# A real-input transform inside a decoder layer: the highest frequency in the slot of the constant one, and the softmax sums scaled on ScalarE

## What was changed

The highest frequency moves to slot 0, which held the constant term. The transformed rows are layer-normed, so their constant term is zero, and slot 256 now holds the sine of frequency 0, which is zero as well. The extra products, copies and subtractions for the highest frequency go. Beside that the softmax sums `den` are scaled on ScalarE and no longer on VectorE.

```diff
-    fwd[:, NF] = nyq
+    fwd[:, 0] = nyq
-    inv[NF] = nyq
+    inv[0] = nyq
 # TensorE, correlations, per t of 2
-                                pe.matmul(st.low[:, t, :], st.pw[:, a, k, rows], inv[:, b, k, :],
-                                          start=(m == 0 and k == 0), stop=False)
-                        for a in range(2):
-                            mm = pe.matmul(st.low[:, t, :], st.nyq[0:1, a, rows], nyq_fix[0:1, :],
-                                           start=False, stop=(a == 1))
+                                mm = pe.matmul(st.low[:, t, :], st.pw[:, a, k, rows], inv[:, b, k, :],
+                                               start=(m == 0 and k == 0), stop=(m == 2 and k == 1))
 # ScalarE
-                    act.wait_ge(st.squared, BK * cf + BK)
-                    act.activation(st.nyq[0:1, 0, :], st.sq[0:1, 2, :], ACT.Copy, scale=2.0 ** SH_POW)
...
+                    act.wait_ge(st.exped, 2 * QT * (cf + 1))
+                    act.activation(st.den[:, :], st.den[:, :], ACT.Copy,
+                                   scale=2.0 ** (SH_Y + SH_G)).then_inc(st.inverted, 1)
                     act.wait_ge(st.scaled, cf + 1)
                     act.activation(st.xsc[:, 0, :, :], st.raw[:, :, :], ACT.Copy).then_inc(st.c_hi, 1)
 # VectorE
-                    dve.scalar_tensor_tensor(st.nyq[0:1, 1, :], st.sq[0:1, 2, :], 2.0 ** SH_POW, st.nyq[0:1, 0, :],
-                                             ALU.mult, ALU.subtract)
...
-                    dve.wait_ge(sw.parts, 4 * cb + 1)
-                    dve.tensor_tensor(sw.y[:, 0:2, :], sw.ac, sw.bd, ALU.add).then_inc(sw.parts, 1)
-                    dve.wait_ge(sw.parts, 4 * cb + 3)
-
-                    dve.tensor_copy(sw.y[0:1, 0, :], sw.ac[0:1, 0, :]).then_inc(sw.mixed, 1)
-                    dve.tensor_tensor(sw.y[:, 2:4, :], sw.bc, sw.ad, ALU.subtract).then_inc(sw.parts, 1)
-                    dve.wait_ge(sw.parts, 4 * cb + 4)
-                    dve.tensor_copy(sw.y[0:1, 2, :], sw.bd[0:1, 0, :]).then_inc(sw.mixed, 1)
+                    dve.wait_ge(sw.parts, 2 * cb + 1)
+                    dve.tensor_tensor(sw.y[:, 0:2, :], sw.ac, sw.bd, ALU.add).then_inc(sw.mixed, 1)
+                    dve.wait_ge(sw.parts, 2 * cb + 2)
+                    dve.tensor_tensor(sw.y[:, 2:4, :], sw.bc, sw.ad, ALU.subtract).then_inc(sw.mixed, 1)
...
-                    dve.wait_ge(st.exped, 2 * QT * (cf + 1))
-                    dve.tensor_scalar(st.den[:, :], st.den[:, :], 2.0 ** (SH_Y + SH_G), None,
-                                      ALU.mult).then_inc(st.inverted, 1)
                     dve.wait_ge(st.inverted, 2 * cf + 1)
                     dve.reciprocal(st.rden[:, :], st.den[:, :]).then_inc(st.inverted, 1)
```

More of the change, by code:

```diff
@@ L71, in transform_tables @@
         both.append(np.stack([hi, lo]).reshape(2, KT, P, D).transpose(2, 0, 1, 3))
-    nyq_fix = ((nyq - 1.0) * 2.0 ** SH_G).astype(np.float16).reshape(1, D)
-    return [np.ascontiguousarray(m) for m in both] + [nyq_fix]
+    return [np.ascontiguousarray(m) for m in both]
 class Core:
@@ L141, in mixing_phase @@
                     for k in range(2))
-        nyq_fix = sb("nyq_fix", [1, D], F16)
         stats, mv = sb("mix_stats", [P, 2 * QT, 6]), sb("mix_mean_var", [P, 2 * QT, 2])
@@ L165, in stream @@
             st.pw = st.ys[:, :, 0:2, :]
-            st.nyq = sb(f"nyq{u}", [1, 2, QC], F16)
             st.corr = sb(f"corr{u}", [P, QT, D + 2])
@@ L248, in _ @@
             sp.dma_start(inv[:, :, :, :], d["inv"]).then_inc(s_inv, 16)
-            sp.dma_start(nyq_fix[:, :], d["nyq_fix"]).then_inc(s_inv, 16)
             sp.dma_start(x1[:, 2 * QT:, :], xv[:, 2 * QT:, :]).then_inc(s_x, 16)
@@ L348, in half @@
                     if is_turn(n, 1):
-                        pe.wait_ge(s_inv, 32)
+                        pe.wait_ge(s_inv, 16)
                     pe.wait_ge(st.pw_hi, cf + 1)
@@ L1604 @@
     arrays = {name: np.ascontiguousarray(inputs[name]) for name in _INS}
-    arrays["fwd"], arrays["inv"], arrays["nyq_fix"] = transform_tables()
+    arrays["fwd"], arrays["inv"] = transform_tables()
     arrays["shift_k"] = np.ascontiguousarray(4 * (np.arange(P, dtype=np.int32) % PACK)).reshape(P, 1)
```

## What the kernel has to compute

```python
x = x + autocorrelation(layernorm(x))      # x: 32 x 64 x 512, float32
x = x + cross_attention(layernorm(x), ctx, bias, mask, Wq, Wk, Wv, Wo)
x = x + ffn(layernorm(x), ...4-bit weights...)

def autocorrelation(x):                    # each row of 512 by itself
    f = rfft(x)
    corr = irfft(f * conj(f), n=512)
    weights, delay = top_k(corr, 6)
    w = softmax(weights)
    return sum_k w[k] * x[(n + delay[k]) % 512]
```

## The kernel as it stood

| | before |
|---|---|
| median of 3 runs (lowest, highest) | 2138.44 us (2135.74, 2141.55) |
| profiled execution, its own time | 2138.91 us |
| its span | 2137.1 us |
| busy: PE, DVE, ACT, POOL | 2055.1, 1295.2, 729.1, 267.0 us |
| PE busy in 60 to 100 and 100 to 140 us | 34.25 and 36.64 of 40 us |
| DVE busy in the same stretches | 37.76 and 37.57 of 40 us |
| PE busy in 300 to 340 us (attention) | 40.00 of 40 us |
| granted TensorE clock, 20 to 60 / 60 to 140 / 140 to 180 / 180 to 220 / 220 to 260 us | 0.79 / 1.00 / 0.91 / 0.97 / 0.91 |

### Its profile

The page is one execution under the profiler, slowest core; times in us unless marked ns, Lnnn a source line. Parts: engine busy times, 40 slices in busy tenths (PEclk is TensorE's granted clock), DMA queues, the critical chain, the costliest instruction groups (busy, mean ns, idle before and its releaser), DMA issues. The chain is left out here.

```text
span 2137.1 us, 40221 instructions
## 1 busy us (share of the span) xinstructions
PE 2055.1 (96%) x17648; PEld 1175.1 (55%) x17648; DVE 1295.2 (61%) x2298; ACT 729.1 (34%) x1124; POOL 267.0 (12%) x174
## 2 busy tenths in 40 slices
PE   6888899999999999999999999999999988999999
PEld 4656465565565555556556555555655554444444
DVE  5999756556555655655655565565565687656401
ACT  3656433333332333333233333333333333222200
POOL 2333210000000000000000000000000012433300
PEclk8999999999999999999999999999999999999999
DMA  3000220110101011010111101011010002332101
GB/s 148 21 21 11 60 66 9 53 51 16 50 11 56 22 40 53 13 50 11 55 33 28 55 11 51 11 56 44 17 55 11 11 1 57 58 62 51 23 35 40
DMA packets 150445, 81.65 MB, mean 38 GB/s; under 512 B 102174, under 2 KB 138399, under 8 KB 150015
## 3 DMA queue, kind: packets, MB, share of 16 engines
q1 hardware_dynamic: 150270, 79.09, 13.7%
HBM read 74.86 MB, written 4.19 MB: 37 GB/s over the span
## 5 line engine op out<-in xcount | busy, mean ns | idle before, releaser
L93 PE MATMUL out_ps<-wo_split,headsT 128*128 128x512 f16 x1536 | 350.6, 380 | 1.0 <-DVE x L1055 1.0
L93 PE MATMUL proj_ps<-xT,wq_split 128*128 128x512 f16 x1536 | 343.4, 380 | 4.3 <-DVE wq_split L1001 3.8
L93 PE MATMUL proj_ps<-wv_split,cT 128*128 128x256 f16 x3072 | 346.5, 273 | 0.0
L93 PE MATMUL proj_ps<-cT,wk_split 128*128 128x512 f16 x1536 | 342.0, 379 | 0.6 <-DVE qT L1007 0.4
L93 PEld LDWEIGHTS proj_ps<-wv_split,cT 128*128 128x128 f16 x3072 | 295.4, 98 | 36.6
L93 PEld LDWEIGHTS proj_ps<-xT,wq_split 128*128 128x128 f16 x1536 | 150.4, 98 | 186.7 <-DVE wq_split L1001 4.3
L781 POOL TENSOR_TENSOR bias<-bias,mask 128x512 f32<-128x512 f32 x64 | 85.3, 1334 | 1341.5 <-DMA bias<-in_fside_Bx32xSxS 1341.5
L93 PEld LDWEIGHTS out_ps<-wo_split,headsT 128*128 128x128 f16 x1536 | 139.6, 98 | 183.1 <-DVE x L1055 43.3
L93 PEld LDWEIGHTS proj_ps<-cT,wk_split 128*128 128x128 f16 x1536 | 147.6, 98 | 167.4 <-DVE qT L1007 0.9
L1007 DVE SCALAR_TENSOR_TENSOR kT<-proj_ps,kT 128x512 f16<-128x512 f32 x128 | 88.5, 692 | 243.1 <-ACT kT L920 243.1
L1007 DVE SCALAR_TENSOR_TENSOR v<-proj_ps,v 128x512 f16<-128x512 f32 x128 | 88.5, 691 | 187.6 <-ACT v L920 187.6
(11 more groups left out here) (164 smaller groups left out, 2322.4 us busy)
## 6 DMA issues: line engine op xcount, KB each, us to landing
bias<-in_fside_Bx32xSxS SPq DMA_DIRECT2D x64, 256.0 KB, 2.9
room<-in_L_xattn_Wq SPq DMA_DIRECT2D x16, 512.0 KB, 3.7
room<-in_L_xattn_Wk SPq DMA_DIRECT2D x16, 512.0 KB, 4.8
room<-in_L_xattn_Wv SPq DMA_DIRECT2D x16, 512.0 KB, 6.6
room<-in_L_xattn_Wo SPq DMA_DIRECT2D x16, 512.0 KB, 7.5
out<-x SPq DMA_DIRECT2D x16, 256.0 KB, 2.0
x<-in_x SPq DMA_DIRECT2D x1, 3072.0 KB, 16.2
gu_raw<-in_L_ffn_gate_qweight SPq DMA_DIRECT2D x40, 64.0 KB, 2.4
```

The lines of the kernel that those rows point to most:

```text
L93: mm = eng.matmul(out, lhs(a, k), rhs(b, k), start=(first and n == 0 and m == 0), stop=(last and n == end and m == len(PASSES) - 1))
```

## Forecast, written ahead of the run

The loop through VectorE and TensorE was taken to pace the mixing phase. Seven half turns at 1.2 us were to save 8.5, the first and last about 2: 2138.4 - 10.5 = 2128 us, 8 in 10 between 2121 and 2134.5.

## On the chip

Change in run time: -1.0%.

| | before | after |
|---|---|---|
| median (lowest, highest) | 2139.20 us (2135.74, 2141.55), 4 runs | 2118.00 us (2116.14, 2119.04), 4 runs |
| profiled execution, its own time | 2138.91 us | 2118.99 us |
| its span | 2137.1 us | 2117.2 us |
| busy: PE, DVE, ACT, POOL | 2055.1, 1295.2, 729.1, 267.0 us | 2040.3, 1273.5, 726.3, 264.6 us |

The ratio is 0.990, with a 95% interval of 0.9885 to 0.9915: 21 us faster. The forecast was 2128 us with a range of 2121 to 2134.5, so the direction came true and the gain was twice what was forecast.

The account below looks back on a forecast made before the run.

Parts of the forecast that it names:

- The scaling of the softmax sums is held back by GpSimd, and the next copy won't inherit the wait: VectorE's scaling of `den`, 1.96 us for two columns, waits for GpSimd's subtraction; the copy to `rowsT` keeps its usual 0.69 us.
- The products on TensorE are cover: Outside the first half turn, removing the four extra products gains nothing, as TensorE would wait for VectorE there anyway.
- 0.9 of margin, plus 0.8 from above, less 0.3, so 1.2 us per half turn: Per half turn: transposes' margin behind GpSimd 0.9, its subtraction earlier by 0.8, new ScalarE scaling costs 0.3; 1.4, taken as 1.2.
- The transposes behind the subtraction: End of a half turn: TensorE's next transposes, at 122.52, also wait for GpSimd's subtraction, ended at 121.60; margin 0.9 us.
- The way down from the product of spectra: Between product of spectra and inverse on VectorE: 0.3 us from the `nyq` subtraction, about 0.5 from two copies.
- for partly hidden terms: Allowance that lowered the saving per half turn from 1.4 to 1.2 us.
- The first half turn and the last: The first, with the four extra products exposed at the lower clock, and the last save about 2 us more.
- The clock: Strongest way to slower: less work costs TensorE clock; up to 16 us back over 80 us, about 2144 us; slower 0.03.
- Attention should only start earlier: Attention, behind the mixing phase, keeps TensorE full and should start earlier without other change.

## Afterwards

### Why the forecast had the right sign and half the size

**The main cause.** VectorE and GpSimd hold each other up in every half turn of the mixing phase (beside a subtraction on GpSimd, a VectorE instruction of 0.16 us takes 1.96), and the change takes away two such meetings and two small copies on the loop. A steady half turn fell from 26.95 to 24.64 us. Seven times 2.31 are 16.2 of the 19.9 us between the two profiled spans. Of the rest TensorE's clock gave 4.5, and the first and the last stretch of the phase together 2.4; the start of attention took 3.4 back. The two parts of the change add up in the half turn: the sums on ScalarE alone gave 1.05, and the highest frequency in slot 0 put GpSimd's last subtraction 1.27 us earlier.

**"The scaling of the softmax sums is held back by GpSimd, and the next copy won't inherit the wait": right.** The scaling of 128x2 values took 1.96 us and ended with GpSimd's subtraction. With the scaling moved to ScalarE and nothing else changed, the copy behind it took its 0.67 us under that subtraction, and the kernel took 2125.9 us against 2137.0. Put one instruction earlier, still on VectorE, the scaling took 0.16 us and the kernel 2118.0 us, as with ScalarE. So the gain is in the meeting avoided, not in the choice of engine.

**"The products on TensorE are cover": right.** Kept against a row of zeros, they left the half turn at 24.64 us in the profiled execution. Only the first one, at the low clock, grew: by 3.2 us, of which some 1.8 are the products, as a kernel without them whose first transform was just as slow took 25.65 us for it and not 27.42. The kernel took 2122.2 us, not clearly apart from 2118.0.

**"0.9 of margin, plus 0.8 from above, less 0.3, so 1.2 us per half turn": the sum was mis-sized, and this is the step that failed.** It put a steady half turn 1.2 us lower, where the runs show 2.31 (and seven times 1.2 are 8.4, not 8.5). The margin was there: TensorE's transposes came 0.92 us behind the end of GpSimd's subtraction before and 0.06 after, so it gave 0.86. The scaling on ScalarE costs 0.24 us. Two terms were short:

- *The transposes behind the subtraction.* The forecast let all 16 wait for GpSimd. Only the eight of the low half do; the other eight, 0.61 us, need just VectorE's copy, and run ahead. Before, that copy was itself late and hid the difference. About 0.43 us: the 16 took 1.05, and what now follows the subtraction takes 0.62.
- *The way down from the product of spectra.* The forecast had 0.3 for the subtraction of the highest frequency and 0.5 for the two copies. The copies gave 0.5, but what lies above them gave 0.77. (The instruction behind the subtraction of the highest frequency did inherit a wait, as was forecast: 0.97 us and not 0.67.) The forecast had costed VectorE's own instructions, while the sum of the products waits for a GpSimd subtraction (1.42 us long before, 0.89 after, for work of 0.67). That subtraction comes earlier by 0.44 us because ScalarE lost a copy of 0.42 us ahead of the instruction that feeds it: with the highest frequency moved alone it came as early, with the sums moved alone as late as before. It is also shorter by 0.33 us; that this is because VectorE, without its instruction for the highest frequency, gets in its way for less time, is read from the rows and was not tested by itself. ScalarE's copy was in the diff, and the forecast gave it no price.

On top, 0.2 us were taken off "for partly hidden terms" without a row behind them. With the terms as measured, 0.86 + 0.43 + 1.27 - 0.24 = 2.32, against 2.31 of the half turn.

**The first half turn and the last, "about 2 more": near, by luck.** The first gave 3.7 us (from 27.92 to 24.19), and not by the four products alone: the lower clock held through it up to the second transform before (11.05 us), but not after (10.64). The last stretch, up to attention, was to give time too and grew by 1.3, as a product in it took 7.03 and not 5.34 us at the lower clock. Together 2.4.

**The clock: named as the danger, and it went the other way.** In the kernel before three of the seven steady half turns ran in part at the lower of TensorE's two levels (1.2 and not 2.4 GHz): 27.72, 29.83 and 27.83 us and not 26.95, with transforms of up to 12.75 us and not 10.64. The clock fell around two of the six places where TensorE idles 1.64 us, ahead of the transposes of the context. After, it idles 0.6 to 0.7 us there, and the full transforms all take 10.64. That is 4.5 us of the profiled difference. In the five other traces in which this gap is 0.28 to 0.76 us the clock doesn't fall between 60 and 210 us either. The change has both signs in it, however: with the highest frequency moved but the sums on VectorE the idle 1.64 us stayed, less work lay around them, and the clock fell at five of the six gaps; from 92 us on every transform was slow, the half turn took 27.4 us, longer than before, and the kernel 2132.4 us. So the danger that the forecast named was real for one half of the change, and the other half removed it. Filling that gap with transposes that do nothing brought the half turn to 25.69 us and the clock to 1.00 in the profiled execution (2125.95 us); in the repeated times the gain wasn't separated from noise. The clock fits the sums of the whole times, too (the parts alone save 11.1 and 4.6 us and the two together 21), but this was not shown apart from noise. The Trainium skill, "TensorE: Matmul & The Clock Gate", section "What's actually happening", says that the throttled state is the default and activity releases it; these traces agree, as the granted clock in 140 to 180 us was 0.91 with the gap open and 1.00 with the 16 transposes in it.

**What was given back: not forecast.** The profiled kernel reached attention 23.3 us earlier and ended 19.9 us earlier. Of the 3.4 us lost, 2.6 lie between the first projection of q and that of k, 9.17 us apart and no longer 6.58. GpSimd's conversion of the mask came earlier against VectorE's layer norm and held two of its 0.16 us steps for 1.88 and 1.75 us. With the mask made some 8 us later the two steps took 0.16 us and the distance was 6.87; the kernel took 2115.6 us, which the repeated times don't settle as a gain over 2118.0. "Attention should only start earlier" was wrong by this. The cause of the last 0.8 us stays open.

### What to carry to other kernels

A VectorE instruction whose time is far above its size and whose end coincides with GpSimd's end was a wait here; ask whether it can run before GpSimd starts, which here was worth as much as moving it to another engine. When small instructions go, follow each engine that lost one, the idle ones too: a 0.42 us copy on ScalarE moved GpSimd and through it VectorE. Where a consumer has two waits, split its work by what each part needs, before taking its start as one.

### What the runs showed of the hardware

- Meetings of VectorE and GpSimd go by instruction and not by size: a 128x2 scaling took 1.95 to 1.97 us beside a GpSimd subtraction of 2.13, and 0.16 in front of it. Copies from PSUM, the memory that TensorE writes, to SBUF took 0.67 us in the same place. The Trainium skill, "SBUF — State Buffer", section "Who interferes with whom", says that the pair of ports which the two engines share is an exclusive lock for the whole instruction; the trace agrees in both directions, as GpSimd's own subtraction of 128x1024 takes 2.13 us where only VectorE's copies from PSUM or that scaling run beside it, and in the middle of the half turn, where VectorE's 1.15 us (after: 0.97 us) instruction ends just behind its start, 2.91 before and 2.58 after.
- At the same idle time of 1.64 us, TensorE's clock fell at two of six gaps with the four extra products and at five of six without them, one trace each; in the six traces with 0.28 to 0.76 us there it fell at none before 210 us. With less work around the same gap TensorE came out slower.
